# Attention and MLP block on one core: both score halves of a head pair ahead of its transposes

### What is the reference?

```python
h = _adaln(x, t_vec, Wss1, bss1)
qkv = _linear(h, Wqkv, bqkv).reshape(B, L, 3, nh, hd)
...
scores = jnp.einsum('bhqd,bhkd->bhqk', q, k) / jnp.sqrt(jnp.asarray(hd, x.dtype))
scores = scores + attn_mask + attn_bias
scores = jnp.where(key_padding_mask[:, None, None, :], big_neg, scores)
w = jax.nn.softmax(scores, axis=-1)
attn_out = jnp.einsum('bhqk,bhkd->bhqd', w, v)
...
x = x + _linear(attn_out, Wproj, bproj)
h2 = _adaln(x, t_vec, Wss2, bss2)
m = _linear(jax.nn.gelu(_linear(h2, Wmlp1, bmlp1), approximate=False), Wmlp2, bmlp2)
return x + m
```

### What was edited?

The loop over the two halves is split: the scores of both halves are issued first, and then the transposes of both halves. The instructions are the same, and so are their waits; the programs of the other engines are unchanged.

```diff
                     for half in range(2):
                         if cur:
                             scores(b, s, half)
+                    for half in range(2):
                         if s >= 3 and cur:
                             transpose_scores(b, s - 3, half)
                         if s < 3 and prev:
                             transpose_scores(b - 1, s + 5, half)
```

### Where does the old version spend its time?

The page is one execution under the profiler, slowest core; times in us unless marked ns, Lnnn a source line. Parts: engine busy times, 40 slices in busy tenths (PEclk is TensorE's granted clock), DMA queues, the critical chain, the costliest instruction groups (busy, mean ns, idle before and its releaser), DMA issues.

```text
span 604.1 us, 16724 instructions
## 1 busy us (share of the span) xinstructions
PE 575.1 (95%) x5219; PEld 520.6 (86%) x5219; DVE 496.5 (82%) x1680; ACT 288.2 (48%) x570; POOL 353.4 (59%) x335
## 2 busy tenths in 40 slices
PE   1769999999999999999999999998999999999998
PEld 1758888888888888888888888787999999999998
DVE  7768999999999999999999999984665766676564
ACT  0415655656556556565565566565243234224330
POOL 5458888789789789788788788992112112111200
PEclk9978999999999999999999999999999999999999
DMA  8498977777786796797787786600000100000011
GB/s 300 148 126 141 153 115 122 140 94 141 139 102 131 140 111 122 139 109 134 128 112 141 109 126 125 81 19 1 18 17 17 35 17 17 32 20 17 17 36 35
DMA packets 56958, 56.29 MB, mean 93 GB/s; under 512 B 4420, under 2 KB 55784, under 8 KB 56936
## 3 DMA queue, kind: packets, MB, share of 16 engines
q1 hardware_dynamic: 56016, 54.54, 53.2%
q10 hardware_dynamic: 920, 1.47, 0.7%
HBM read 35.02 MB, written 20.97 MB: 93 GB/s over the span
## 4 chain that ended last, share of the span: by engine, by line
PE 90%; DVE 5%; DMA 2%; issue 2%; POOL 1%; ACT 0%; SPq 0%; DVEq 0%; POOLq 0%
PE trans_ps L827 18%; PE scores_ps L815 10%; PE attn_ps L841 10%; PE attn_ps L773 5%; PE attn_ps L772 5%; PE attn_ps L774 5%; PE job_y L772 3%; PE job_y L781 3%; PE scores_ps L772 3%; PE trans_ps L772 3%; PE job_x L772 3%; PE trans_ps L774 3%; PE scores_ps L774 3%; PE trans_ps L773 3%; PE scores_ps L773 3%; PE job_x L774 2%
## 5 line engine op out<-in xcount | busy, mean ns | idle before, releaser
L288 POOL TENSOR_TENSOR shifted<-shifted,row_max 128x512 f32<-128x512 f32 x256 | 272.7, 1090 | 65.2 <-DVE row_max L598 63.5
L598 DVE CUSTOM_DVE_ANT_0 shifted<-scores_ps,bias 128x256 f32<-128x256 f32 x512 | 185.9, 418 | 16.4 <-PE scores_ps L815 14.4
L382 ACT ACTIVATE probs_t<-trans_ps 128x512 f32<-128x512 f32 x256 | 150.2, 598 | 89.5 <-PE trans_ps L827 84.0
L827 PE MATMUL trans_ps<-ident,shifted 128*128 128x128 f32 x1024 | 154.5, 273 | 0.0
L815 PE MATMUL scores_ps<-stack 96*128 96x256 f32 x512 | 121.6, 320 | 6.9 <-DMA stack<-qk_parts 4.3
L827 PEld LDWEIGHTS trans_ps<-ident,shifted 128*128 128x128 f32 x1024 | 119.5, 141 | 0.0
L359 ACT ACTIVATE hT<-job_y,mod 128x256 f32<-128x256 f32 x64 | 32.6, 560 | 126.0 <-PE job_y L781 110.6
L815 PEld LDWEIGHTS scores_ps<-stack 96*128 96x128 f32 x512 | 79.2, 195 | 12.1 <-issue 4.8
L277 POOL TENSOR_TENSOR ln_rs<-ln_ve,minus_half 128x2 f32<-128x2 f32 x32 | 22.4, 700 | 112.5 <-DVE ln_ve L495 112.4
L841 PE MATMUL attn_ps<-probs_t,v_ones 128*32 128x256 f32 x1024 | 68.5, 385 | 0.7 <-ACT probs_t L382 0.7
L772 PE MATMUL attn_ps<-w_hi,gelu_hi 128*128 128x256 f32 x240 | 68.6, 286 | 0.0
(11 more groups left out here) (135 smaller groups left out, 1257.5 us busy)
## 6 DMA issues: line engine op xcount, KB each, us to landing
qk_parts<-qk SPq DMA_DIRECT2D x64, 256.0 KB, 2.3
stack<-qk_parts SPq DMA_DIRECT2D x128, 128.0 KB, 6.3
stack<-qk_parts SPq DMA_DIRECT2D x32, 256.0 KB, 4.5
tokens<-in_x_dram SPq DMA_DIRECT2D x16, 256.0 KB, 6.4
out_dram<-result SPq DMA_DIRECT2D x15, 256.0 KB, 2.1
probs_t<-in_L_cond_Wmlp_dram SPq DMA_DIRECT2D x1, 1024.0 KB, 9.1
result<-in_L_cond_Wmlp_dram SPq DMA_DIRECT2D x4, 256.0 KB, 6.7
shifted<-in_L_cond_Wqkv_dram SPq DMA_DIRECT2D x1, 768.0 KB, 6.6
```

Source lines behind the costliest of these rows:

```text
L288: pool.tensor_tensor(s, s, row_max[:, u, :].unsqueeze(2).to_broadcast([P, 2, S]), ALU.subtract).then_inc(shift_done, 1)
L382: act.activation(probs_t[:, 2 * (p % 4) + kt], trans_ps[kt][:], ACT.Exp).then_inc(exp_done, 1)
L598: dve.tensor_tensor_reduce(out=shifted[:, u % 8, k], in0=scores_ps[qt][:, k], in1=bias[:, qt], scale=1.0, scalar=-FLT_MAX, op0=ALU.add, op ...
L827: last = pe.transpose(trans_ps[kt][:, k, qt * P:(qt + 1) * P], shifted[:, 2 * (p % 4) + qt, k, kt * P:(kt + 1) * P], ident[:])
```

### What were the times without the change?

| what | before |
|---|---|
| median of 3 runs | 606.22 us |
| profiled execution: its time / its span | 606.01 us / 604.1 us |
| TensorE matmuls busy | 575.1 us (95%) |
| VectorE busy | 496.5 us (82%) |
| GpSimd busy | 353.4 us (59%) |
| ScalarE busy | 288.2 us (48%) |
| from 200 to 222 us: TensorE / VectorE / GpSimd busy | 22.00 / 21.18 / 18.89 us of 22 |
| granted TensorE clock there | 1.00 |

### What did the forecast say?

The prediction took TensorE, only just ahead of VectorE, to bound the attention phase; about 15 of the 16 sequences times 0.43 us gave 6.4 us more, less a little, so 612.3 us, with a range of 606.5 to 616.

### Faster or slower?

Change in run time: +1.3%.

The changed kernel took 615.25 us (median of 5 runs, 614.76 to 615.96), beside 606.79 us for the kernel before (605.79 to 607.60, on the same chip). The ratio is 1.0131, with a 95% interval of 1.0117 to 1.0145: slower by 8.46 us.

What follows compares the result with a forecast made beforehand.

Steps and rivals of the forecast that it cites:

- No gain from streaming: Transposes on TensorE: four take 0.44 us in the chain, about 0.11 each, whatever stands beside them, so the order gains nothing.
- The wait of step 7: Second score half of step 7 on TensorE waits for VectorE until 217.26; all eight transposes follow; 0.43 us per sequence.
- The smaller waits: TensorE's waits in steps 1 and 5: should be absorbed by step 7's, as VectorE works without pause from step 2.
- The sum: Whole kernel: about 15 of the 16 sequences times 0.43 us give 6.4 us, less a little: 612.3 us.
- The way to a faster kernel: More VectorE slack in most sequences: waits vanish, grouping saves some 0.02 us at about 128 pairs, 604 us; chance of faster 0.11.

### Why the direction and the main cause were right, and the size too small

The main cause of the 8.46 us is a wait of TensorE for VectorE in step 7 of each sequence. The second score half of a step may start when VectorE has taken the row maximum of the same half of the step before, which frees its PSUM bank. Steps 6 and 7 have no other TensorE job between them. In the old order four transposes ran while VectorE finished; in the new one they stand behind the waiting matmuls. With the new order in step 7 alone the kernel took 612.87 us against 607.07, and the period, the time from a point in one sequence to the same point in the next, grew from 23.19 to 23.63 us: 0.44 of the 0.58 us that the whole change costs.

- **No gain from streaming.** The prediction had the transposes at some 0.11 us each, whatever stands beside them. That held: eight in a row last 0.88 us in the chain, two groups of four lasted 0.44 us each. With the new order in steps 0, 2, 3 and 4 alone the kernel took 607.63 us against 607.25, which is no difference that can be told.
- **The wait of step 7.** It was forecast from the moment when VectorE ends the second half of step 6, 0.06 us before TensorE may go on, as a delay of 0.43 us. It came 0.06 us after that maximum and cost 0.44 us by itself.
- **The smaller waits.** This is the step that failed. The prediction said that the waits of steps 1 and 5 would be absorbed, because VectorE works without a pause from step 2 to step 7 and so sets when step 7 may start, whatever TensorE does before. For step 1 that was right in its effect: the four score matmuls of step 1, together 0.64 us, hold no wait in the kernel after, and have one of 0.24 us once steps 5 and 7 alone are put back in the old order, which left the kernel at 611.59 us. The wait of step 7 holds TensorE while VectorE works on, so VectorE comes to step 1 with a lead. For step 5 it was wrong: with the new order in step 5 alone the period grew by 0.15 us and the time by 1.8 us. VectorE has no unbroken chain there. In step 3 its copy of V starts some 0.07 us after the end of TensorE's products of probabilities and V, before the change as after it, and with 0.54 us of VectorE's work in step 3 left out it stood still for 0.51 us until TensorE had ended the products of step 3, and the wait of step 7 stayed as it was. Before step 6 it depends on TensorE too: its first maximum of step 6 starts 0.66 us after TensorE's first score matmul of that step, in the kernel before (215.08 to 215.74) as in the kernel after (220.12 to 220.78); with the new order in step 5 alone it is 0.66 us again, and VectorE idles 0.10 us before it. So what holds TensorE in step 5 holds step 6 on both engines, and the wait of step 7 is added to it: 0.44 + 0.15 = 0.59 us, beside 0.58 measured.
- **The sum.** 15 sequences were forecast and 8.46 / 0.58 = 14.6 is what the loss is worth, so the count was about right; the term of one sequence was 0.43 where 0.58 us was to be had. The forecast of 612.3 us lacks what step 5 costs, 14.6 x 0.15 = 2.2 us, and most of the rest is that the kernel before took 606.79 us beside this run instead of 606.22.
- **The way to a faster kernel.** It was that most sequences might have no such waits, and that grouping like matmuls saves some 0.02 us at each pair. No run shows such a saving: four score matmuls and eight transposes last 0.48 and 0.88 us in the chain, twice 0.24 and 0.44 us. And the sequences have the waits: from the second sequence to the twelfth every period grew by the same 0.57 to 0.59 us.

The reading that TensorE was busy throughout, 22.00 of 22 us, told little: in the kernel after, TensorE counts 7.6 us more of busy time (582.7 to 575.1 us) with the same 5219 matmuls, so most of the new waits count as busy. The Trainium skill, Perfetto Trace Analysis, section Tensor Engine Instruction, says that the profiler estimates the end of a matmul and doesn't observe it; the trace agrees, since the waiting score group of step 5 is recorded as 0.87 us of matmuls without idle time, where the same group lasts 0.72 us in step 6.

What stays open: with 5 and 7 put back, 0.35 of the 0.35 to 0.44 us that were left in the period were read from the trace as the wait of step 1 (0.24 us) and as a later exponential that holds the first transposes of step 7 (0.11 us). That they are the cause together is shown, since the loss went when steps 1 and 6 were put back as well (607.63 us against 607.25); neither was tried alone. Nor does a faster VectorE in step 6 alone undo the loss: with 0.54 us of its work in step 6 left out, that wait shrank to some 0.08 us, but one of 0.35 us came up in step 1, and the kernel still took 610.78 us.

### What carries over to other kernels?

In a program of one engine that works through double-buffered stages, what stands between two uses of a buffer pair is slack for the engine that empties it. Moving it behind the second use turns into a wait what of that slack the other engine needed, at most as much as is moved: of the 0.44 us moved in each step here, 0.44 us in step 7, 0.15 us in step 5 and nothing in steps 0, 2, 3 and 4. Look for the place where two uses follow each other with the least between them, and ask of each further wait where the time of its releaser starts: a later wait covers it only if the releaser runs on meanwhile, and adds to it if the releaser had itself to wait for the delayed engine. Compare the length of a group with that of its like elsewhere, since a short wait of TensorE shows neither as idle time nor in its busy share.

### What did the runs show of the hardware?

Two instructions of VectorE changed their length with their place in time, at the same shape. The copy of V, 128x512 float32, took 0.47 us in the median of the run with VectorE's step 3 shortened and 0.73 us in the kernel after; in the attention phase the subtraction that makes `hT_lo`, 128x512, took 1.51 us in the median of the run with VectorE's step 6 shortened and 1.08 us in the kernel after. GpSimd was subtracting row maxima during all four, one after the other. The lead that VectorE had won in step 6 was mostly lost to this, 0.43 of 0.54 us.

The traces say what sets the lengths. Here are the GpSimd subtraction that runs when `hT_lo` starts, in the kernel after and in the run with step 6 shortened, and `hT_lo` in the kernel after (the other one, 1.51 us from 221.05, stands with that run) and in the MLP of the kernel before, where no GpSimd instruction runs beside it:

```profile
223.64 1.04 POOL L288 TENSOR_TENSOR shifted<-shifted,row_max 128x512 f32<-128x512 f32 x1
224.14 1.08 DVE L513 TENSOR_TENSOR hT_lo<-hT,hT_hi 128x512 fp32r<-128x512 f32 x1
...
220.99 1.03 POOL L288 TENSOR_TENSOR shifted<-shifted,row_max 128x512 f32<-128x512 f32 x1
...
428.00 0.69 DVE L513 TENSOR_TENSOR hT_lo<-hT,hT_hi 128x512 fp32r<-128x512 f32 x1
```

`hT_lo` ends at 225.22 and 222.56, 0.54 us after the end of that subtraction (224.68 and 222.02), whether it began 0.50 us after the subtraction or 0.06 us after it. In the fifth to the fourteenth sequence of all eight kernels it is 0.54 to 0.55 us, and 0.28 to 0.29 us for the copy of V, which took 0.42 us in the first sequence, where no GpSimd instruction ran. So both wait for the GpSimd instruction that is running when they start. The wait of step 5 hangs on this as well: with step 3 shortened, the copy met less of such an instruction, took 0.47 us, and the wait of step 5 went.

The Trainium skill, SBUF — State Buffer, section SBUF: two separate sides, says that VectorE and GpSimd share a pair of ports under an exclusive lock: an instruction of VectorE in a mode that uses both ports, or one with two SBUF inputs beside a GpSimd instruction that reads SBUF, and the instruction of GpSimd exclude each other, and the one that starts first keeps the pair until it has ended. The lengths above agree, 1.08 and 1.51 us by where the GpSimd subtraction ends; that the ports are what VectorE waits for is not shown by a run.
